# Wider value matmuls in a graph-attention and expert-layer kernel, and no matmuls on constants

## The chip, the cores and the metric

The kernel runs on one core of one Trainium2 chip. The metric is device time in microseconds of one execution, as the median of several. Five engines work side by side: PE (TensorE, the matmul array), DVE (VectorE), ACT (ScalarE), POOL (GpSimd) and SP (SyncE, which only issues transfers here). They meet through semaphores: an instruction may wait until a counter has reached a value, and may raise one when it ends. PE loads a stationary operand (a weight load, written PEld in the profile) and then moves the columns of a second operand past it; results land in PSUM, in banks of 512 fp32 columns for each of 128 partitions.

## The reference, cut to what matters

The input `x` holds 64 graphs of 128 nodes with 128 features, and an adjacency mask for each graph. The reference computes a graph attention layer and then a layer of eight experts of which each row uses two:

```
h = (layernorm(x) @ W.T) in 4 heads of 32
e = leaky_relu(a_src + a_dst.T), masked by adj, softmax over neighbours -> alpha
x = x + alpha @ h                                   # per head, 128x128 by 128x32
probs = softmax(layernorm(x) @ gate_w + gate_b); top 2 of 8
x = x + sum over the two experts of weight * (gelu(y @ W1 + b1) @ W2 + b2),  y = layernorm(x)
```

All of it is in fp32. The change touches `alpha @ h`.

## The kernel before

The attention part takes the 64 graphs in 16 groups of T = 4 graphs. A software pipeline of steps c runs over the groups; in one step PE works on one new group's projection, on the four heads of the current group, and on the gate and the routing sums of older groups. The order of PE's instructions is written out by hand in `step` (L680): in each of the four slots s of a step PE does `turn_unit` (four transposes of the probabilities p of one head, L614), `value_unit` (four matmuls of those transposed probabilities with h, L629) and `score_unit` (a 512-column mask matmul L598 and four small matmuls L601 that build the scores e). Between them stand `h_half` twice a step (the projection, L644), `turn_rows2` (L655), `gate_unit` (L662), the transposes of the score parts (L712) and `rank_unit` (L672 to L677).

Around PE one head travels like this: PE builds e; ACT applies a Relu (L461); DVE combines the two into z and its row minimum (L867); ACT takes the Exp (L473) into p; PE transposes p; ACT copies the result out of PSUM into pT (L447); PE multiplies pT with h. On ACT the order is also fixed: Exp of one head, copy of the head before, Relu of the next, with `h_half` (L496, scaling the projection into the tile h), the copy xn2T and the mask between.

The tile `h` has HS = 165 columns for each graph: five blocks of HD1 = 33, of which the first four hold the heads' 32 values and a column of ones (so that the value matmul also gives the softmax denominator), and the fifth holds the attention terms. `value_unit` reads the 33 columns of its own head and writes them into `pv_ps`, two PSUM banks with two graphs each, at `(t % 2 * H + hd) * HD1`. `normalise` (L914, DVE) divides by the denominators once all four heads of a group are done.

An fp32 matmul appears as two instructions in the profile, each with a weight load of its own; an fp32 transpose and a bf16 matmul appear as one.

PE also runs matmuls on a constant tile of ones, through `spin` (L569): 14 at the start of its program, 3 after the first matmul, and 5 after each of the two `h_half` of the first group. Nothing reads their results; each has 512 bf16 columns.

The expert part follows when all rows are routed: 155 units, each with an up matmul (L749), a Gelu on ACT and a down matmul (L760, L761), the rows of a tile having been gathered and transposed (L740) before.

Of the kernel before, what the change touches and what calls it, by code (L numbers as in the profile page):

```python
# [26 lines left out]
def bass_gat_moe_kernel(nc, x, xT, adj, w_rows, w_cols, att_cols, gate_w, gate_b, w1, b1, w2, b2,  # L27
# [5 lines left out]
    P = 128  # L33
    G = 64
    T = 4
    GROUPS = G // T
    H, HD = 4, 32
# [33 lines left out]
    HD1 = HD + 1  # L71
    HW = P + 2 * H
    HB = HD * (H + 1)
    HS = HD1 * (H + 1)
    SD = HD1 * H
    AHEAD = T * E
    TOTAL = AHEAD + T * PAIRS
    LOADS, RN, HN = 4, 4, 3
# [4 lines left out]
    with ctx:  # L83
        def sb(name, shape, dt=f32):
            return ctx.enter_context(nc.sbuf_tensor(name, shape, dt))

        def sem(name):
            return ctx.enter_context(nc.semaphore(name))
# [10 lines left out]
        ones = sb("ones", [P, P], bf16)  # L99
# [25 lines left out]
        h = [sb(f"h{i}", [P, T, HS]) for i in range(HN)]  # L125
# [9 lines left out]
        p = [sb(f"p{i}", [P, T, P]) for i in range(2)]  # L135
        pT = [sb(f"pT{i}", [P, T, P]) for i in range(2)]
# [44 lines left out]
        bank = [ctx.enter_context(nc.psum_tensor(f"bank{i}", [P, 512], f32)) for i in range(8)]  # L181
        e_ps, pT_ps, pv_ps = bank[0:2], bank[2:4], (bank[4], bank[6])
# [6 lines left out]
        pool_const, plan_in = sem("pool_const"), sem("plan_in")  # L189
# [8 lines left out]
        rs1_made, h_done, h_made, cols_made, rows_done = map(sem, ("rs1_made", "h_done", "h_made", "cols_made", "rows_done"))  # L198
# [47 lines left out]
        def real(q):  # L246
            return 0 <= q < GROUPS
# [6 lines left out]
        def unit(c, hd, back):  # L254

            i = hd - back
            q, hd = c - 1 + i // H, i % H
            return q, hd, q * H + hd
# [4 lines left out]
        class Listed:  # L263
# [5 lines left out]
            def word(self, u):  # L269

                b = u // BLOCK
                if b not in self.loaded:
                    _, self.loaded[b] = nc.values_load_multi_w_load_instructions(
                        table[0:1, b * WORDS:(b + 1) * WORDS], engines=[self.engine], min_val=0, max_val=2 ** 20 - 1,
                        skip_runtime_bounds_check_because="its fields are masked to their widths")
                return self.loaded[b][u % BLOCK // 2]
# [288 lines left out]
        def _(pe):  # L565
            mm, tr = nc.tensor.matmul, nc.tensor.transpose


            def spin(count, out=bank[0][:]):  # L569

                for _ in range(count):
                    n = out.shape[1] // P
                    mm(out, ones[:], ones[:].unsqueeze(1).broadcast_to([P, n, P]), start=True, stop=True)

            pe.wait_ge(pool_const, 2)
            spin(14)
            pe.wait_ge(weights_in, 16 * 3)
            pe.wait_ge(att_made, 1)
            mm(seven[:, 0:2 * H], w_raw[:], att[:], start=True, stop=True).then_inc(wu_ps, 1)
            spin(3)  # L580
            pe.wait_ge(const_made, 1)
            pe.wait_ge(pool_const, N_CONST)
            pe.wait_ge(wu_made, 2)
# [33 lines left out]
            def value_unit(c, hd):  # L617

                q, hd, u = unit(c, hd, 2)
                if not real(q):  # L620
                    return
                pe.wait_ge(pT_made, u + 1)
                for t in range(T):
                    if hd == 0 and t % 2 == 0:
                        pe.wait_ge(h_made, 2 * q + t // 2 + 1)
                        if q >= 1:
                            pe.wait_ge(outn_made, 2 * (q - 1) + t // 2 + 1)
                    at = (t % 2 * H + hd) * HD1
                    last = mm(pv_ps[t // 2][:, at:at + HD1], pT[hd % 2][:, t, :], h[q % HN][:, t, hd * HD1:(hd + 1) * HD1],  # L629
                              start=True, stop=True)  # L630
                last.then_inc(pv_done, 1)

            def h_half(q, half):

                if half == 0:
                    pe.wait_ge(xT_in[q % LOADS], 16 * (q // LOADS + 1))
                    if q >= 1:
                        pe.wait_ge(rows_made, q)
                    else:
                        pe.wait_ge(wu_made, 4)  # L640
                else:
                    pe.wait_ge(h_made, 2 * q + 1)
                for i in range(2):
                    last = mm(five[:, i * HB:(i + 1) * HB], xT_in_[q % LOADS][:, 2 * half + i, :], wu[:], start=True, stop=True)  # L644
                last.then_inc(h_done, 1)
                if q == 0:
                    spin(5)

            def turn_rows2(q):

# [14 lines left out]
            def rank_unit(q, v):  # L665
# [3 lines left out]
                if real(v):  # L669
                    pe.wait_ge(lg_read, v + 1)  # L670
                ahead, total = seven[:, AHEAD:TOTAL], seven[:, TOTAL:TOTAL + PAIRS]
                mm(ahead, before[:], member[:].rearrange("p t g -> p (t g)"), start=True, stop=False)  # L672
                for t in range(T - 1):
                    mm(seven[:, AHEAD + (t + 1) * PAIRS:TOTAL].rearrange("p (t g) -> p t g", g=PAIRS), ones[:],
                       member[:, t, :].unsqueeze(1).broadcast_to([P, T - 1 - t, PAIRS]), start=False, stop=(t == T - 2))
# [4 lines left out]
            def step(c):  # L680
# [3 lines left out]
                for s in range(H):  # L684
                    if s == 0:
                        score_unit(c, s)
                        if real(f):
                            h_half(f, 0)
                        turn_unit(c, s)
                        value_unit(c, s)  # L690
                        if real(v):
                            turn_rows2(v)
                    if s == 1:
                        turn_unit(c, s)
                        value_unit(c, s)
                        score_unit(c, s)
                        if real(f):
                            h_half(f, 1)
                    if s == 2:
                        turn_unit(c, s)  # L700
                        value_unit(c, s)
                        score_unit(c, s)
                        if real(v):
                            gate_unit(v)
# [23 lines left out]
            for i in range(HALF):  # L728
                mm(seven[0:1, 0:NU], codes[:, i:i + 1], listed[:, i, :], start=(i == 0), stop=False)
                last = mm(seven[0:1, 0:NU], codes[:, HALF:HALF + 1], listed[:, i, :], start=False, stop=(i == HALF - 1))  # L730
# [61 lines left out]
        def _(dve):  # L792
# [7 lines left out]
            for par in range(2):  # L800
                for side in range(2):

                    at = side * SIDE + 3 * (1 - side)
# [4 lines left out]
            for hd in range(H):  # L808
                part = slice(hd * HD, (hd + 1) * HD)
                last = dve.tensor_copy(att[part, :].rearrange("p (s h) -> p s h", s=2)[:, :, hd], att_raw[part, :])  # L810
# [60 lines left out]
            def split_sd(q):  # L871
# [7 lines left out]
                part = [place[:, :, :, :, i] for i in range(3)]  # L879
                sd = h[q % HN][:, :, SD:SD + 2 * H].rearrange("p t (s h) -> p s t h", s=2)  # L880
                rest = [sd_rest[:, i].rearrange("p s (t h) -> p s t h", t=T) for i in range(2)]
# [32 lines left out]
            def normalise(q):  # L914

                norm.start(q)
                dve.wait_ge(pv_done, H * (q + 1))
                whole = [pv_ps[i][:, 0:2 * H * HD1].rearrange("p (t h n) -> p t h n", t=2, h=H) for i in range(2)]
                for i in range(2):
                    norm.mark(dve.reciprocal(rden[:, 2 * i:2 * i + 2, :], whole[i][:, :, :, HD]))  # L920
                norm.wait()
                if q >= 1:
                    dve.wait_ge(x2_made, q)
                for i in range(2):
                    tt(outn[:, 2 * i:2 * i + 2, :].rearrange("p t (h n) -> p t h n", h=H), whole[i][:, :, :, 0:HD],
                       rden[:, 2 * i:2 * i + 2, :].unsqueeze(3).broadcast_to([P, 2, H, HD]), ALU.mult).then_inc(outn_made, 1)
                norm.end()
# [76 lines left out]
            def find_slots(q):  # L1004

                slots.start(q)
                dve.wait_ge(rank_done, q + 1)
                ahead = seven[:, AHEAD:TOTAL].rearrange("p (t g) -> p t g", t=T)
                slots.mark(tt(rank[:, 0], each(run[q % 2][:], PAIRS), ahead, ALU.add))
# [15 lines left out]
            def step(c):  # L1025
# [29 lines left out]
                if real(b):  # L1055
                    normalise(b)
# [19 lines left out]
            count, end_, start_, gap, some, begun, met = (seg[:, i, :] for i in range(7))  # L1076
# [157 lines left out]
```

## Time and profile before

| what | value |
|---|---|
| time, median of 3 runs | 600.53 us (600.15 to 601.68) |
| the profiled execution's own time | 602.39 us |
| its span | 600.6 us |
| PE busy | 503.3 us, 84% of the span |
| DVE, ACT, POOL busy | 323.8, 287.2, 257.1 us |
| mean granted TensorE clock | 0.66 of full speed |

The span is the time from the program's first instruction to its last in one profiled execution; that execution took 1.8 us more in all. The attention part fills the span from about 20 us to 385 us, the expert part from about 405 us on; between them the engines sort and list the work. "Granted clock" is the share of TensorE's full 2.4 GHz that the chip let through: 1.00 is 2.4 GHz, 0.50 is 1.2 GHz. In the 40 slices of the page each digit stands for 15 us. Busy time of PE is the union of its matmuls' spans, and says nothing of how many columns were moved in it.

### The profile page before, as it was taken

What the parts mean: (1) busy time and instruction counts of PE and PEld (TensorE: products, weight loads), DVE (VectorE), ACT (ScalarE), POOL (GpSimd) and SP (SyncE); (2) the same over time, 40 slices, a digit from 0 to 9 for tenths busy, and PEclk for the clock granted to TensorE, in tenths of its full rate; (3) what the DMA queues carried; (4) which work ended last, traced back from release to release, by engine and by line L of the source; (5) the groups of instructions that cost most, each with busy time, mean ns of one, the idle gap of its engine ahead of it and who ended that gap; (6) DMA issues with size and microseconds to landing.
All of it is one profiled execution on the core that took longest, in us unless ns stands there. A gap on an engine that the chain in (4) does not pass through costs nothing.

```text
span 600.6 us, 12917 instructions
## 1 busy us (share of the span) xinstructions
PE 503.3 (84%) x3141; PEld 447.6 (75%) x3165; DVE 323.8 (54%) x1774; ACT 287.2 (48%) x873; POOL 257.1 (43%) x309
## 2 busy tenths in 40 slices
PE   6598898898898898898898899416699999999995
PEld 3386787786786786786787689305599999999995
DVE  4344364563553653654554555854756666666553
ACT  2355535535634644644554555103256556566553
POOL 4101220531522522523513414665774777775443
PEclk9655555555555555555555555557799999999999
DMA  8401101101101101100000000111221111111110
GB/s 261 128 16 41 40 0 41 61 15 45 59 11 51 59 11 50 61 5 16 21 6 16 20 2 20 35 50 45 60 61 32 58 58 54 57 58 41 34 33 28
DMA packets 17351, 26.43 MB, mean 44 GB/s; under 512 B 5632, under 2 KB 10112, under 8 KB 17280
## 3 DMA queue, kind: packets, MB, share of 16 engines
q0 software_dynamic: 6144, 13.64, 7.3%
q1 hardware_dynamic: 10704, 11.82, 6.2%
q8 instruction: 30, 0.49, 0.3%
q14 instruction: 41, 0.34, 0.2%
q10 hardware_dynamic: 432, 0.13, 0.1%
HBM read 16.67 MB, written 8.91 MB: 43 GB/s over the span
## 4 chain that ended last, share of the span: by engine, by line
PE 68%; issue 11%; POOL 7%; ACT 5%; DVE 4%; DMA 2%; SPq 1%; DVEq 1%; POOLq 0%; ACTq 0%
PE bank L629 16%; PE bank L614 10%; PE bank L749 8%; PE bank L644 7%; PE bank L760 7%; PE bank L601 6%; POOL out L429 5%; PE bank L662 4%; ACT p L473 3%; PE bank L598 3%; PE bank L712 2%; PE bank L655 2%; POOL rows_by_pair L382 2%; PE bank L740 1%; ACT xn2T L447 1%
## 5 line engine op out<-in xcount | busy, mean ns | idle before, releaser
L867 DVE CUSTOM_DVE_ANT_0 z<-bank,w 128x128 f32<-128x128 f32 x256 | 59.0, 287 | 120.7 <-ACT w L461 120.7
L629 PEld LDWEIGHTS bank<-h,pT 128*128 128x128 f32 x512 | 117.1, 334 | 0.0
L749 PE MATMUL bank<-x_all,WS 128*128 x620 | 104.7, 293 | 9.3 <-issue 5.3
L629 PE MATMUL bank<-h,pT 128*128 128x33 f32 x512 | 112.3, 385 | 0.0
L614 PE MATMUL bank<-ident,p 128*128 128x128 f32 x256 | 69.0, 425 | 37.9 <-ACT p L473 37.9
L545 ACT ACTIVATE gT<-bank,WS 128x128 f32<-128x128 f32 x310 | 90.8, 372 | 18.7 <-PE bank L749 18.5
L760 PE MATMUL bank<-experts,gT 128*128 x620 | 96.7, 280 | 0.0
L749 PEld LDWEIGHTS bank<-x_all,WS 128*128 128x128 f32 x620 | 84.4, 198 | 13.3 <-issue 8.5
L1150 DVE SCALAR_TENSOR_TENSOR XR<-bank,XR 128x128 f32 x155 | 54.4, 351 | 68.5 <-PE bank L761 62.6
L388 POOL TENSOR_SCALAR var_eps<-R 128x4 f32<-128x4 f32 x16 | 3.7, 232 | 204.3 <-DVE R L840 204.3
L473 ACT ACTIVATE p<-z,nmax 128x128 f32<-128x128 f32 x256 | 81.3, 394 | 10.8 <-DVE nmax L867 10.8
L614 PEld LDWEIGHTS bank<-ident,p 128*128 128x128 f32 x256 | 51.4, 227 | 45.3 <-ACT p L473 44.6
L760 PEld LDWEIGHTS bank<-experts,gT 128*128 128x128 f32 x620 | 84.0, 197 | 0.0
L429 POOL DMA_INDIRECT out<-XR x64 | 62.6, 978 | 45.9 <-DVE XR L1150 36.7
L461 ACT ACTIVATE w<-bank 128x512 f32<-128x512 f32 x64 | 38.3, 598 | 88.8 <-PE bank L601 88.8
L420 POOL DMA_INDIRECT XR<-rows_by_pair,row_at x64 | 61.8, 965 | 25.7 <-issue 14.9
L382 POOL DMA_INDIRECT rows_by_pair<-R,slot_i x64 | 63.4, 991 | 17.9 <-issue 17.9
L496 ACT ACTIVATE h<-bank,rs 128x160 f32<-128x160 f32 x64 | 21.8, 391 | 79.4 <-PE bank L644 79.4
L554 ACT ACTIVATE x_all<-bank 128x128 f32<-128x128 f32 x64 | 17.8, 278 | 83.1 <-PE bank L740 83.1
L1132 DVE COPY WS<-experts 128x258 f32 x155 | 48.9, 317 | 1.0 <-DVE table L1124 1.0
L601 PE MATMUL bank<-rows 6*128 6x128 bf16 x256 | 38.5, 302 | 9.7 <-issue 8.3
L644 PE MATMUL bank<-wu,xT 128*128 128x160 f32 x128 | 44.6, 502 | 1.5 <-ACT h L496 0.9
(138 smaller groups left out, 703.9 us busy)
## 6 DMA issues: line engine op xcount, KB each, us to landing
x_all<-in_x SPq DMA_DIRECT2D x16, 256.0 KB, 2.6
xT<-in_xT SPq DMA_DIRECT2D x16, 256.0 KB, 2.9
experts<-in_w SPq DMA_DIRECT2D x2, 1024.0 KB, 8.5
adj_all<-in_adj SPq DMA_DIRECT2D x16, 64.0 KB, 2.8
rows_by_pair<-R,slot_i POOLq DMA_INDIRECT x64, 2.3
XR<-rows_by_pair,row_at POOLq DMA_INDIRECT x64, 2.5
out<-XR POOLq DMA_INDIRECT x64, 2.3
experts<-b_parts SPq DMA_DIRECT2D x24, 0.2 KB
```

What stands on the lines that cost most here:

```text
L382: pool.indirect_dma_start(rows_dram, bass.IndirectOffsetOnAxis(ap=slot_i[q % 2][:, t:t + 1], axis=0), R[q % RN][:, t, :].bitcast(i32), Non ...
L420: pool.indirect_dma_start(XR[:, t, :].bitcast(i32), None, rows_dram, bass.IndirectOffsetOnAxis(ap=row_at[:, t:t + 1], axis=0)).then_inc(ro ...
L429: pool.indirect_dma_start(out, bass.IndirectOffsetOnAxis(ap=XR[:, t, ID:ID + 1].bitcast(u32), axis=0), XR[:, t, 0:P], None).then_inc(y_out ...
L473: last = act.activation(p[hd % 2][:, t, :], z[hd % 2][:, t, :], ACT.Exp, scale=-1.0, bias=nmax[hd % 2][:, t:t + 1])
L545: last = act.activation(gT[u % RING][:, i, :], up_ps[u % UPS][:, i * P:(i + 1) * P], ACT.Gelu, bias=WS[u % RING][:, B1C + i:B1C + i + 1])
L601: last = mm(e_ps[hd % 2][:, t * P:(t + 1) * P], rows[q % 2][part, 0, t, :], rows[q % 2][part, 1, t, :], start=False, stop=(t == T - 1))
L614: last = tr(pT_ps[hd % 2][:, t * P:(t + 1) * P], p[hd % 2][:, t, :], ident[:])
L629: last = mm(pv_ps[t // 2][:, at:at + HD1], pT[hd % 2][:, t, :], h[q % HN][:, t, hd * HD1:(hd + 1) * HD1], start=True, stop=True)
L644: last = mm(five[:, i * HB:(i + 1) * HB], xT_in_[q % LOADS][:, 2 * half + i, :], wu[:], start=True, stop=True)
L749: last = mm(up_ps[u % UPS][:, i * P:(i + 1) * P], WS[u % RING][:, i * P:(i + 1) * P], tile, start=True, stop=True)
L760: mm(ps, gT[u % RING][:, i, :], parts[i], start=(i == 0), stop=False)
L867: last = dve.tensor_tensor_reduce(z[i][:, t, :], e_ps[i][:, t * P:(t + 1) * P], w[i][:, t, :], -1.0, FAR, ALU.add, ALU.min, nmax[i][:, t:t ...
```

## The change

In `value_unit` each matmul now reads up to H * HD1 = 132 columns of h from its own head's first column on, beyond its own 33: for head 0 all four heads' columns, for the later heads those of the heads after it, the attention terms, and columns of the next graph. The tile h of a group is read as one run of T * HS = 660 columns, so the last graph's matmul is cut to what is left: 99 columns for head 2 and 66 for head 3. The output starts at the head's own place, and each graph now has 256 PSUM columns (`OUT`) of its own, since head 3 writes columns 99 to 231. A later head overwrites the surplus that an earlier one left in its place; what lies beyond column 132 is not read. `normalise` picks the 132 columns out of each 256. The wait on `h_made` asks for both halves of the group's projection at once, since the columns may come from the next graph. And `spin` with its 27 matmuls is gone.

```
-            pe.wait_ge(pool_const, 2)
-            spin(14)
             pe.wait_ge(weights_in, 16 * 3)
             pe.wait_ge(att_made, 1)
             mm(seven[:, 0:2 * H], w_raw[:], att[:], start=True, stop=True).then_inc(wu_ps, 1)
-            spin(3)
...
                 pe.wait_ge(pT_made, u + 1)
+                values = h[q % HN][:].rearrange("p t n -> p (t n)")
                 for t in range(T):
                     if hd == 0 and t % 2 == 0:
-                        pe.wait_ge(h_made, 2 * q + t // 2 + 1)
+                        pe.wait_ge(h_made, 2 * (q + 1))
...
-                    at = (t % 2 * H + hd) * HD1
-                    last = mm(pv_ps[t // 2][:, at:at + HD1], pT[hd % 2][:, t, :], h[q % HN][:, t, hd * HD1:(hd + 1) * HD1],
+                    first = t * HS + hd * HD1
+                    wide = min(H * HD1, T * HS - first)
+                    at = t % 2 * OUT + hd * HD1
+                    last = mm(pv_ps[t // 2][:, at:at + wide], pT[hd % 2][:, t, :], values[:, first:first + wide],
                               start=True, stop=True)
...
-                if q == 0:
-                    spin(5)
...
-                whole = [pv_ps[i][:, 0:2 * H * HD1].rearrange("p (t h n) -> p t h n", t=2, h=H) for i in range(2)]
+                whole = [pv_ps[i][:].rearrange("p (t n) -> p t n", t=2)[:, :, 0:H * HD1].rearrange("p t (h n) -> p t h n", h=H)
+                         for i in range(2)]
```

PE's order at the start of its program, before the change (the tile `ones` is the constant, `wu,xT` the projection, `identb,cols` the transposes of the score parts):

```order
L573 MATMUL bank<-ones 128x512 x14
L579 MATMUL bank<-att,w_raw 128x8
L573 MATMUL bank<-ones 128x512 x3
L585 MATMUL bank<-wu_raw,centre 128x136
L586 MATMUL bank<-gw,centre 128x8
L644 MATMUL bank<-wu,xT 128x160 x2
L573 MATMUL bank<-ones 128x512 x5
L644 MATMUL bank<-wu,xT 128x160 x2
L573 MATMUL bank<-ones 128x512 x5
L712 MATMUL bank<-identb,cols 128x128 x8
```

and the same place after it:

```order
L572 MATMUL bank<-att,w_raw 128x8
L577 MATMUL bank<-wu_raw,centre 128x136
L578 MATMUL bank<-gw,centre 128x8
L639 MATMUL bank<-wu,xT 128x160 x4
L705 MATMUL bank<-identb,cols 128x128 x8
```

Only the matmuls on `ones` are gone; the others keep their order. PE's order in the middle of the attention part, from a group's first half of the projection on, before the change (`ident,p` transposes probabilities, `h,pT` is the value matmul, `ident,R` turns rows for the gate):

```order
L644 MATMUL bank<-wu,xT 128x160 x2
L614 MATMUL bank<-ident,p 128x128 x4
L629 MATMUL bank<-h,pT 128x33 x4
L655 MATMUL bank<-ident,R 128x128 x4
L614 MATMUL bank<-ident,p 128x128 x4
L629 MATMUL bank<-h,pT 128x33 x4
L598 MATMUL bank<-mask,identb 128x512
```

and after it:

```order
L639 MATMUL bank<-wu,xT 128x160 x2
L606 MATMUL bank<-ident,p 128x128 x4
L624 MATMUL bank<-h,pT 128x132 x3
L624 MATMUL bank<-h,pT 128x99
L648 MATMUL bank<-ident,R 128x128 x4
L606 MATMUL bank<-ident,p 128x128 x4
L624 MATMUL bank<-h,pT 128x132 x3
L624 MATMUL bank<-h,pT 128x66
L590 MATMUL bank<-mask,identb 128x512
```

Nothing has moved: there are as many matmuls as before in the same order, and only the columns of the value matmuls differ. The other engines keep their instructions and their order too.

## Rows read from the trace of the kernel before

**Rows 1.** The page: busy time by engine, and the granted clock in 40 slices.
```profile
PE 503.3 (84%) x3141; PEld 447.6 (75%) x3165; DVE 323.8 (54%) x1774; ACT 287.2 (48%) x873; POOL 257.1 (43%) x309
...
PEclk9655555555555555555555555557799999999999
```

**Rows 2.** Stretches: length, busy us of each engine, granted clock, DMA share, GB/s.
```profile
210.53:233.41 22.88, 19.75 (x103) 17.45 (x105) 11.71 (x83) 11.31 (x32) 7.93 (x10) 0.50 0.12 40
...
30.00:390.00 360.00, 309.46 (x1590) 271.28 (x1611) 187.32 (x1268) 176.41 (x479) 114.98 (x146) 0.50 0.09 29
410.00:415.00 5.00, 4.68 (x25) 4.64 (x26) 1.26 (x5) 2.16 (x8) 1.89 (x2) 0.57 0.15 44
415.00:420.00 5.00, 2.77 (x25) 2.35 (x23) 3.32 (x12) 1.83 (x8) 2.53 (x3) 1.00 0.09 26
425.00:430.00 5.00, 2.33 (x15) 2.07 (x15) 3.69 (x12) 1.42 (x5) 3.78 (x5) 0.79 0.21 62
435.00:440.00 5.00, 5.00 (x34) 4.86 (x34) 2.17 (x8) 1.97 (x8) 3.78 (x5) 0.68 0.21 61
```

**Rows 3.** PE in order of time, one attention step: start, us, what, [idle before <-releaser].
```profile
213.84 1.75 PE L629 MATMUL bank<-h,pT 128*128 128x33 f32 x8
...
217.91 1.44 PE L644 MATMUL bank<-wu,xT 128*128 128x160 f32 x4
219.14 1.06 PE L614 MATMUL bank<-ident,p 128*128 128x128 f32 x4
219.99 1.75 PE L629 MATMUL bank<-h,pT 128*128 128x33 f32 x8
221.56 1.09 PE L655 MATMUL bank<-ident,R 128*128 128x128 f32 x4
...
229.79 1.11 PE L614 MATMUL bank<-ident,p 128*128 128x128 f32 x4 [2.41 <-ACT p L473]
```

**Rows 4.** PE in order of time, start of the expert part.
```profile
413.23 1.06 PE L760 MATMUL bank<-experts,gT 128*128 x4
414.08 0.31 PE L761 MATMUL bank<-experts,ones 128*128 x1
...
415.35 0.61 PE L749 MATMUL bank<-x_all,WS 128*128 x4
415.80 0.61 PE L760 MATMUL bank<-experts,gT 128*128 x4
```

**Rows 5.** ACT in order of time, the same attention step.
```profile
227.42 0.68 ACT L496 ACTIVATE h<-bank,rs 128x160 f32<-128x160 f32 x2 [5.11 <-PE bank L644]
...
228.46 1.27 ACT L473 ACTIVATE p<-z,nmax 128x128 f32<-128x128 f32 x4
...
230.11 0.60 ACT L461 ACTIVATE w<-bank 128x512 f32<-128x512 f32 x1
...
231.71 1.28 ACT L473 ACTIVATE p<-z,nmax 128x128 f32<-128x128 f32 x4 [0.48 <-DVE nmax L867]
...
233.45 0.60 ACT L461 ACTIVATE w<-bank 128x512 f32<-128x512 f32 x1
```

**Rows 6.** The page's groups: busy us, mean ns of one, idle before.
```profile
L629 PEld LDWEIGHTS bank<-h,pT 128*128 128x128 f32 x512 | 117.1, 334 | 0.0
...
L629 PE MATMUL bank<-h,pT 128*128 128x33 f32 x512 | 112.3, 385 | 0.0
```

**Rows 7.** PE in order of time, the start.
```profile
1.19 4.89 PE L573 MATMUL bank<-ones 128*128 128x512 bf16 x14 [1.19 <-POOL ones L342]
...
12.65 0.81 PE L644 MATMUL bank<-wu,xT 128*128 128x160 f32 x4 [0.92 <-ACT h L496]
...
17.23 0.62 PE L712 MATMUL bank<-identb,cols 128*128 128x128 bf16 x8 [2.69 <-DVE cols L894]
19.25 0.60 PE L601 MATMUL bank<-rows 6*128 6x128 bf16 x4 [1.39 <-DVE rows L1066]
```

**Rows 8.** DVE in order of time, the start.
```profile
13.55 0.17 DVE L850 CAST b_parts<-b_raw 32x32 bf16<-32x32 f32 x1 [3.82 <-DMA b_raw<-in_b]
```

More of the change, by code:

```diff
@@ L75, in bass_gat_moe_kernel @@
     SD = HD1 * H
+    OUT = 2 * P
     AHEAD = T * E
@@ L566, in _ @@
             mm, tr = nc.tensor.matmul, nc.tensor.transpose
[L569 to L573, printed above, removed]
-            pe.wait_ge(pool_const, 2)
-            spin(14)
             pe.wait_ge(weights_in, 16 * 3)
```

## The prediction

> **What bounds the kernel now.** I read the page first: PE is busy for 84% of the span and no other engine for more than 54%, while the granted clock stands at 5 tenths from the third slice to the end of the attention part and at full speed through the expert part [rows 1]. So PE is the engine to look at, and in the attention part it runs at 1.2 GHz, the lower of its two levels. The stretches say the same: from 30 to 390 us PE is busy for 309.46 of 360 us at a clock of 0.50 [rows 2]. One step of the pipeline (one group of four graphs, 16 of them) is 22.88 us, of which DVE and ACT need 11.71 and 11.31 [rows 2]. PE in order of time shows one hole in a step that matters, 2.41 us in which it waits for ACT's Exp [rows 3]; that Exp stands behind ACT's scaling of h, which itself waited 5.11 us for PE [rows 5]. The other 20.5 us of the step are PE's own work, back to back.
>
> What the reader is to see next is where the clock changes. In the expert part it rises within 410 to 415 us, when PE is busy for 4.68 of 5 us, and again within 435 to 440, at 5.00 of 5; between the two it falls within 425 to 430, when PE is busy for 2.33 us [rows 2]. But a busy PE alone does not do it: the attention part is busy for 86% over 360 us, in runs of 20 us without a hole worth naming, and the clock never rises. The difference that I see is in what moves. The expert matmuls move 128 columns past each load; a value matmul moves 33 past a load of 128 columns, and its load takes 334 ns in the mean, longer than the columns can need [rows 6]. The busy time of the value matmuls is thus mostly that of loads. The Trainium skill (TensorE: Matmul & The Clock Gate, Part 1, "What's actually happening") says that a busy PE releases the clock. Read as the busy time of the page, the attention part speaks against it: 309.46 of 360 us and 0.50; by that reading the change would alter nothing in the clock.
>
> **The change part by part.**
>
> Columns. 256 value matmuls (512 instructions) grow from 33 to 132 columns; per group one of the 16 is cut to 99 and one to 66. Their price at 1.2 GHz: eight value instructions now take 1.57 us (219.99 to 221.56), or 0.196 each; four transposes with 128 columns take 0.85 us (219.14 to 219.99), or 0.213 each [rows 3], as do the expert matmuls with 128 columns at the same clock, 413.23 to 414.08 for four [rows 4]. Scaled to 132 columns that is 0.219, so a unit of eight takes 1.75 instead of 1.57 us, 0.18 more; four units a step make 0.7 us, and 64 units 11.5, less some 1 us for the cut ones: 11 us if the clock stays. Bounds: zero, if the load hides the columns; 0.307 an instruction, as with the 160-column projection (1.23 us for four [rows 3]), which would be 64 x 8 x 0.111 = 57 us. I take 11, as the 128-column rows are nearest.
>
> Clock. What a full clock gives back is read from the expert part: four 128-column instructions take 0.85 us before the rise and 0.45 after it (415.35 to 415.80) [rows 4]. PE's 20.5 us of a step plus 0.7 become 10.6, with the hole of 2.41 about 13.0. Then another chain is late: ACT's Relu, DVE's z, ACT's Exp and copy, Relu of the next head. Where PE does not hold it, it goes round in 3.34 us (Relu at 230.11, Exp at 231.71 after waiting for DVE, next Relu at 233.45 [rows 5]), so four heads need 13.4 us. Besides, ACT has the two halves of h with a small copy behind each, 1.04 us from 227.42 to 228.46 [rows 5] and somewhat less the other time: 15.1. For PE work that this chain must wait out I add 0.9 and take 16.0 us a step, between 13.0 (PE alone) and 23.6 (no gain). A step at full clock saves 22.9 - 16.0 = 6.9 us, one at half clock costs 0.7.
>
> How many steps. The first few run at half clock until it rises; and at full clock PE has some 10 us of work in 16 and its hole, so that the clock may fall as it did within 425 to 430, and rise again when the stream is dense. I count 13 of 16 steps as fast: 13 x 6.9 = 90 saved, 3 x 0.7 = 2 lost.
>
> The constants. The 27 matmuls on ones stand where PE waits anyhow: the first 14 end at 6.1 us (1.19 + 4.89), when the weights are still being prepared; those of the first group lie ahead of a projection at 12.65 that still waits 0.92 us for ACT, and ahead of transposes at 17.23 that wait 2.69 us for DVE [rows 7]. So their removal gives nothing. It costs the full clock at the start. The projection's second half at 12.65 would come some 1 us later, and DVE's conversion waits until 13.55 for a transfer of b2 [rows 8] with other work behind it, so that is covered; the transposes and the first scores, 0.62 and 0.60 us at 17.23 and 19.25 [rows 7], are not, and cost 0.4 us. If the cover failed, 2 us.
>
> Waits and DVE. The wait on both halves of h at a group's first value matmul asks for a projection made a step earlier; it ends at once. The reciprocals and products on DVE touch as many elements as before, at another stride: nothing. No transfer moves.
>
> Sum against the profiled execution: 602.4 - 90 + 2 + 0.4 = 515. That execution is 1.9 us above the median of 600.53, so in terms of medians 513 us.
>
> **The rivals.**
>
> B, the clock rises only now and then. Transposes may not keep it up. A step has six sets of them, 5.1 us (0.85 each [rows 3]), and the longest run of plain matmuls, from the value unit at 213.84 to the transposes at 219.14 [rows 3], is 5.3 us with the narrow routing sums in it. For it: no stretch here shows a rise on transposes. Against it: the stretch 410 to 415 has some too, and rose. With 5 of 16 steps fast: 602.4 - 34.5 + 7.7 + 0.4 - 1.9 = 574, from 551 (8 fast) to 597 (2). The Trainium skill (TensorE: Matmul & The Clock Gate, Part 4) says that a transpose does not count as a busy PE in the same way and does not bring the full clock; by that rule this rival is the likelier one, and no run here shows transposes alone for long enough.
>
> C, slower: the clock does not rise at all. Then the 0.18 us on each of the 64 value units stands on PE, the engine that sets the step, and nothing gives it back: 602.4 + 11 + 0.4 - 1.9 = 612, from 603 to 615. It decides if the stream after the change, with its transposes, score matmuls on six rows, 8-column gate and hole of 2.41 us between the wide value units, is still of the kind that left the clock at 0.50 for 360 us. For it: 360 us of a busy PE at 0.50. Against it: the value unit then moves as many columns for each load as the expert matmuls that raised the clock.
>
> D, no difference: the columns hide behind the loads and the clock stays, or one fast step pays for the columns: 599 to 602.
>
> E, the change does more than I take: the clock rises at once, never falls, and the chain on ACT closes at 15.1 us or less: 602.4 - 16 x 7.8 - 1.5 = 476.
>
> **How the numbers follow.** Forecast 0.50, its own range 485 to 545 (16 fast steps of 16.0 us give 490 and of 15.7 us 485; 9 of them give 544); B 0.26; C 0.16; D 0.05; E 0.03. About 0.3% is what a measurement of this kernel can tell from no change. Faster is the forecast, B and E less the edge of B: 0.78; same 0.05, slower 0.17. The range of 8 in 10 runs from 482, below which E lies, to 604, above which most of C lies: 0.03 and 0.16 are left out.
>
> **What would show it.** Right: digits of 9 in the granted clock in most slices of the attention part, steps of about 16 us, value instructions at some 0.11 us each, and a DVE and an ACT that PE waits for. B would show a clock that changes every few steps. C would show 5 in all slices, steps of 23.6 us and value instructions at 0.22. If the clock is full and the step is still above 18 us, my chain on ACT and DVE is too short, and the releaser of PE's transposes names what I missed. At the start, the transposes of the score parts should begin within 1 us of 17.2.

## The result and the profile after

The changed kernel takes 529.03 us in the median (523.85 to 530.34) against 600.34 for the kernel before: a ratio of 0.880, 95% interval 0.873 to 0.886, so faster. The forecast was 513 us with a range of 482 to 604. The profiled execution took 530.28 us, its span 528.4. Here and below a time is the median of all executions of a kernel, while a ratio and its interval are of its fast ones, so that the two can differ by up to 1%.

The page of the changed kernel, busy time by engine and granted clock in 40 slices of 13.2 us, answers to [rows 1]:

```profile
PE 417.1 (79%) x3115; PEld 366.1 (69%) x3138; DVE 328.4 (62%) x1774; ACT 284.6 (54%) x873; POOL 257.7 (49%) x309
...
PEclk9998888678888778995787865596999999999999
```

PE lost 86 us of busy time though it moves more columns; DVE, ACT and POOL are within 5 us of where they were. The row of 5s is gone, but the digits of 9 that I had forecast for most slices are not there: 6 to 8 means a clock that goes up and down within a slice. (The first three digits are no full clock: the records of the clock begin at its first change, here at 34.7 us, and what lies before counts as 1.00. The first value unit, at 30.16 us, takes 1.97 us, the time that it takes at half clock further down.)

Stretches of the changed kernel, columns as in [rows 2]; two steps from one hole of PE to the next, the attention part from the first rise to the last fall, and the stretches around one fall:

```profile
34.70:307.70 273.00, 219.76 (x1535) 183.17 (x1556) 180.87 (x1203) 168.21 (x465) 109.86 (x140) 0.82 0.12 37
154.10:167.80 13.70, 10.40 (x94) 8.55 (x92) 10.02 (x71) 8.64 (x26) 5.30 (x6) 1.00 0.15 47
167.80:178.00 10.20, 9.84 (x57) 8.20 (x56) 5.23 (x30) 3.72 (x10) 2.70 (x5) 0.50 0.07 26
150.64:167.40 16.76, 13.45 (x104) 10.98 (x105) 12.52 (x83) 11.22 (x32) 8.00 (x11) 0.90 0.16 53
167.40:187.02 19.62, 16.19 (x102) 13.35 (x105) 12.52 (x83) 11.14 (x32) 7.98 (x11) 0.74 0.14 46
```

The clock is at 0.82 in the mean over the attention part, where it was 0.50. Steps take 16.76 and 19.62 us here, by the share of full clock in each; the twelve from the hole that ends at 60.56 us to the one at 277.42 take 18.07 in the mean instead of 22.86 (from 69.92 to 344.23 in the kernel before). The rows that bound these twelve steps, and the first expert matmul, before:

```profile
69.92 1.11 PE L614 MATMUL bank<-ident,p 128*128 128x128 f32 x4 [2.41 <-ACT p L473]
...
344.23 1.11 PE L614 MATMUL bank<-ident,p 128*128 128x128 f32 x4 [2.41 <-ACT p L473]
...
410.32 2.05 PE L749 MATMUL bank<-x_all,WS 128*128 x8 [0.53 <-ACT x_all L554]
```

and after:

```profile
60.56 0.66 PE L606 MATMUL bank<-ident,p 128*128 128x128 f32 x4 [2.41 <-ACT p L474]
...
277.42 1.11 PE L606 MATMUL bank<-ident,p 128*128 128x128 f32 x4 [2.41 <-ACT p L474]
...
337.92 2.04 PE L742 MATMUL bank<-x_all,WS 128*128 x8 [0.52 <-ACT x_all L555]
```

The first expert matmul comes 72.4 us earlier. Of these, 9.4 us are gained before the twelve steps, 57.4 in them, and 5.6 between the last hole and the expert part, which itself is as it was.

PE in order of time, what answers to [rows 3]; the last part of a step at full clock, up to the hole behind which the clock falls, and a value unit of the next step, at half clock:

```profile
156.09 1.07 PE L624 MATMUL bank<-h,pT 128*128 128x132 f32 x8
156.99 0.21 PE L665 MATMUL bank<-member,before 128*128 128x112 bf16 x1
...
164.18 0.81 PE L639 MATMUL bank<-wu,xT 128*128 128x160 f32 x4
167.40 0.78 PE L606 MATMUL bank<-ident,p 128*128 128x128 f32 x4 [2.41 <-ACT p L474]
...
193.22 1.97 PE L624 MATMUL bank<-h,pT 128*128 128x132 f32 x8
194.97 0.28 PE L665 MATMUL bank<-member,before 128*128 128x112 bf16 x1
```

A value unit from its start to the next matmul takes 0.90 us at full clock (156.09 to 156.99) and 1.75 at half (193.22 to 194.97): the 0.11 an instruction and the 1.75 of the working. The hole of 2.41 us before the second head's transposes is still there, to the hundredth, and right behind it, at 167.8 us, the clock falls.

ACT around that hole, which answers to [rows 5]:

```profile
165.02 0.68 ACT L497 ACTIVATE h<-bank,rs 128x160 f32<-128x160 f32 x2 [2.00 <-PE bank L639]
165.59 0.60 ACT L448 ACTIVATE xn2T<-bank 128x512 f32<-128x512 f32 x1
166.07 1.28 ACT L474 ACTIVATE p<-z,nmax 128x128 f32<-128x128 f32 x4
```

PE waits for the Exp, which stands behind the scaling of h and the copy xn2T; ACT itself waited 2.00 us for PE's projection. A faster PE makes this chain no shorter: from the scaling to PE's transposes it is 2.38 us here (165.02 to 167.40) and was 2.37 (227.42 to 229.79 in [rows 5] and [rows 3]).

PE at the start, which answers to [rows 7]:

```profile
12.86 1.44 PE L639 MATMUL bank<-wu,xT 128*128 128x160 f32 x4 [1.46 <-ACT h L497]
16.50 1.03 PE L705 MATMUL bank<-identb,cols 128*128 128x128 bf16 x8 [2.20 <-DVE cols L887]
```

The projection runs at half clock (1.44 us instead of 0.81) and the transposes of the score parts still wait 2.20 us for DVE, so the missing clock is covered up to there.

### The profile page after: what moved, and what is told of

Its sections match the earlier page's. It is cut to its first block, busy times and chain, and to the rows that moved or that the text cites. A ratio compares the mean times of both kernels' runs of the same rounds, so it can differ in the third digit from the quotient of the medians.

```text
span 528.4 us, 12864 instructions
## 1 busy us (share of the span) xinstructions
PE 417.1 (79%) x3115; PEld 366.1 (69%) x3138; DVE 328.4 (62%) x1774; ACT 284.6 (54%) x873; POOL 257.7 (49%) x309
## 4 chain that ended last, share of the span: by engine, by line
PE 55%; issue 14%; ACT 13%; POOL 7%; DVE 5%; DMA 2%; SPq 1%; DVEq 1%; ACTq 0%; POOLq 0%
PE bank L624 12%; PE bank L742 9%; ACT p L474 9%; PE bank L753 8%; PE bank L606 7%; POOL out L430 5%; PE bank L593 4%; PE bank L655 4%; PE bank L639 3%; PE bank L705 2%; PE bank L590 2%; POOL rows_by_pair L383 2%; PE bank L733 2%; ACT xn2T L448 1%; ACT h L497 1%
## 5 line engine op out<-in xcount | busy, mean ns | idle before, releaser
L624 PE MATMUL bank<-h,pT 128*128 128x132 f32 (+2 forms) x512 | 90.0, 332 | 0.0
L606 PE MATMUL bank<-ident,p 128*128 128x128 f32 x256 | 49.7, 327 | 49.3 <-ACT p L474 49.1
L624 PEld LDWEIGHTS bank<-h,pT 128*128 128x128 f32 x512 | 82.1, 240 | 2.2
L606 PEld LDWEIGHTS bank<-ident,p 128*128 128x128 f32 x256 | 33.3, 165 | 59.6 <-ACT p L474 59.5
L448 ACT ACTIVATE pT<-bank 128x512 f32<-128x512 f32 x64 | 37.3, 583 | 0.1
L754 PE MATMUL bank<-experts,ones 128*128 x155 | 34.6, 224 | 0.0
```

Source lines behind the costliest of these rows:

```text
L606: last = tr(pT_ps[hd % 2][:, t * P:(t + 1) * P], p[hd % 2][:, t, :], ident[:])
L624: last = mm(pv_ps[t // 2][:, at:at + wide], pT[hd % 2][:, t, :], values[:, first:first + wide], start=True, stop=True)
```

## The experiments

My theory: the columns moved raise the clock, the constants did nothing, and the clock falls again because of the hole. The rivals: the constants or the waits matter; transposes do not count; the clock falls because PE has too little to do anywhere.

**The two parts alone.** The wide matmuls with the ones put back:

```
...
+            pe.wait_ge(pool_const, 2)
+            spin(14)
...
+            spin(3)
...
+                if q == 0:
+                    spin(5)
```

> The wide value matmuls with the 27 matmuls on ones put back. Theory (the columns alone brought the gain, the ones stood in waits): the same as the changed kernel, 524 to 531 us, the clock full from about 5 to 18 us and then changing every step as in the changed kernel. Rival (taking the ones away helped): above 533 us, or (they held the clock up): below 520 us.

Measured 526.25 us, ratio to before 0.875 (0.869 to 0.880), which overlaps the changed kernel's interval. And the kernel before with the ones taken away (the opposite edit):

> Value matmuls of 33 columns as before, only the matmuls on ones are taken away. Theory: 599 to 602 us, the clock at half from the start to the expert part. Rival (the ones matter by themselves): off from 600.3 by more than 2 us.

Measured 601.0 us, ratio 1.001 (0.999 to 1.003). Its clock has no record before the expert part, so the half clock is read from durations: four transposes from 219.04 to 219.89, a value unit from there to 221.46, as in [rows 3].

```profile
219.04 1.06 PE L611 MATMUL bank<-ident,p 128*128 128x128 f32 x4
219.89 1.75 PE L626 MATMUL bank<-h,pT 128*128 128x33 f32 x8
221.46 1.09 PE L650 MATMUL bank<-ident,R 128*128 128x128 f32 x4
```

The whole gain is that of the wide matmuls; the constants were worth nothing that can be measured.

**The number of columns.** At most 66, and at most 99, in place of 132:

```
-                    wide = min(H * HD1, T * HS - first)
+                    wide = min(2 * HD1, T * HS - first)      # and 3 * HD1
```

> The changed kernel with at most 66 columns in each value matmul. Theory (the columns moved past each load raise the clock): it rises seldom, 550 to 600 us, and a value instruction at half clock costs no more than the 0.213 us of its load. Rival (it is the order, the wait on both halves or the PSUM places, not the number of columns): 524 to 531 us as with 132.

> The changed kernel with at most 99 columns in each value matmul. Theory: between the widths 66 and 132 in time and in the share of the attention part at full clock, 530 to 565 us. Rival (not the number of columns): 524 to 531 us.

Measured 565.41 (ratio 0.943, 0.939 to 0.947) and 551.95 us (0.919, 0.911 to 0.927; its executions took 545.09 to 556.78, all of them between those of 66 and of 132 columns). With 33 columns at 600 and 132 at 529 that is a ladder, and the clock makes it: from first rise to last fall of the attention part it is 0.67 with 66 columns and 0.76 with 99 (the first figure after the five busy times is the clock):

```profile
42.60:332.00 289.40, 244.26 (x1466) 211.86 (x1486) 166.90 (x1155) 161.14 (x443) 103.42 (x132) 0.67 0.11 34
```

```profile
32.90:312.00 279.10, 230.84 (x1518) 196.06 (x1538) 172.28 (x1170) 166.02 (x459) 103.39 (x132) 0.76 0.11 35
```

The order, the waits and the PSUM places are the same in all three, so it is the columns.

**Transposes.** The kernel before, 33 columns, with each set of transposes done twice:

```
-                for t in range(T):
+                for t in range(2 * T):
+                    t = t % T
                     last = tr(pT_ps[hd % 2][:, t * P:(t + 1) * P], p[hd % 2][:, t, :], ident[:])
```

> The kernel before (33 columns) with each of the four transposes of the probabilities of a head done twice, the second over the first. Theory (columns moved raise the clock, transposes too): the clock rises in the attention part and changes as in the changed kernel, 530 to 575 us. Rival (transposes do not count, as in rival B of the prediction): the clock stays at half and 64 times 0.85 us are added on PE, 650 to 656 us.

Measured 578.83 us (569.89 to 582.31), ratio 0.953 (0.947 to 0.960): more work in the same order, and faster. The median is 4 us above the range that I gave, and one of the four executions is inside it; all are far from the 650 of the rival. In PE's order of time, here that of the longest execution, the clock rises at 147.8 us, within the value unit that follows eight transposes; the stretches show the two levels on either side, and the whole.

```profile
145.46 1.91 PE L615 MATMUL bank<-ident,p 128*128 128x128 f32 x8
147.17 1.30 PE L630 MATMUL bank<-h,pT 128*128 128x33 f32 x8
```

```profile
86.40:332.00 245.60, 207.42 (x1409) 183.05 (x1433) 146.29 (x983) 134.74 (x372) 90.22 (x114) 0.75 0.11 34
...
137.60:147.80 10.20, 9.28 (x49) 8.62 (x49) 5.45 (x32) 4.71 (x12) 3.62 (x5) 0.50 0.19 67
147.80:158.00 10.20, 8.04 (x71) 6.67 (x72) 6.92 (x51) 6.41 (x20) 4.33 (x5) 1.00 0.08 21
```

With the value matmuls left narrow, only transposes were added; the clock went from 0.50 to 0.75 from 86 us on. The hole of 2.41 us is still there in each step (it ends at 138.52 and at 159.03), so the clock did not rise because a wait had gone. So fp32 transposes do count towards the clock, and rival B's reason falls; that they raise it with no other matmul between them, this run does not show. (The Trainium skill, TensorE: Matmul & The Clock Gate, Part 4, says that the full clock does not engage for transposes; here adding nothing but transposes brought it, 0.75 in the mean instead of 0.50.)

**The hole filled.** The changed kernel, with ones moved where PE waits for ACT:

```
                 last.then_inc(h_done, 1)
+                if half == 1:
+                    for _ in range(5):
+                        mm(pT_ps[1][:], ones[:], ones[:].unsqueeze(1).broadcast_to([P, T, P]), start=True, stop=True)
```

> The changed kernel with five matmuls of 512 columns on ones put into PE's wait for ACT in each step, right after the second half of the projection (1.07 us at full clock, 2.13 at half, in a hole of 2.41). Theory (the clock falls because of that hole): the clock stays up through nearly the whole attention part, steps of 15.3 to 16 us instead of 18.1, 485 to 497 us. Rival (it falls because PE has too little to do at full clock anywhere in the step): falls go on elsewhere, 520 to 535 us.

Measured 510.19 us, ratio 0.847 (0.845 to 0.849). The clock holds as the theory said, at 0.96 from 29 to 288 us; the time is 13 us above what I gave, since a full-clock step is 16.34 us (from one gate unit to the next, 127.08 to 143.42) where I had put 15.3 to 16, and the few falls that are left make other steps 17.8. Five of these six falls come at another, shorter wait, some 0.94 us for DVE's score parts: the one at 145.15 us lies inside the wait of the first row below the stretch.

```profile
29.10:288.00 258.90, 208.77 (x1633) 165.13 (x1655) 181.70 (x1214) 170.93 (x474) 109.08 (x140) 0.96 0.13 40
```

```profile
145.41 1.03 PE L708 MATMUL bank<-identb,cols 128*128 128x128 bf16 x8 [0.94 <-DVE cols L890]
...
155.91 0.81 PE L639 MATMUL bank<-wu,xT 128*128 128x160 f32 x4
156.56 1.24 PE L643 MATMUL bank<-ones 128*128 128x512 bf16 x5
159.14 0.66 PE L606 MATMUL bank<-ident,p 128*128 128x128 f32 x4 [1.33 <-ACT p L474]
```

The ones lie within the same 2.4 us (1.24 and 1.33 of waiting, less an overlap): they shorten no wait, and still 19 us go. That is the clock alone, so what PE does or leaves undone in the hole is what brought it down. The ones both end idle time and move columns there; the next edits take the hole away without them.

**The hole taken away.** ACT's second half of h and xn2T behind the Exp that PE waits for, in the changed kernel and in the one with 33 columns:

```
                     exp_unit(c, s)
+                    if s == 2:
+                        second_half()      # h_half(f, 1) and xn2T, no longer at s == 1
                     pT_unit(c, s)
```

> The changed kernel with ACT's second half of h and the copy xn2T moved behind the next head's Exp, which is what PE waits for in its hole. Theory: the hole shrinks from 2.41 us to under 1, the clock falls less often, steps of 15 to 16.5 us, 485 to 505 us. Rival (the chain Relu, z, Exp, copy on ACT and DVE sets the step, and the wait turns up at the next head): 520 to 530 us.

> The kernel before with the same move on ACT. Theory: the clock stays at half through the attention part, the hole of 2.41 us goes and nothing else is late, since PE sets the step: 20.5 us a step, 562 us. Rival (the hole turns up elsewhere in the step): 590 to 600 us. If the clock rises without the hole: below 545 us.

Measured 499.21 us (ratio 0.828, 0.825 to 0.831) and 579.02 (0.964, 0.962 to 0.966). The first met its expectation; the second did not give the 38 us, because the wait came back one place further on, as 0.89 us before the value unit, which now waits for the copy pT. PE in order of time, first of the 132-column version (its profiled execution took 507.87 us), then of the 33-column one:

```profile
138.60 0.66 PE L609 MATMUL bank<-ident,p 128*128 128x128 f32 x4 [0.37 <-ACT p L474]
140.13 1.17 PE L627 MATMUL bank<-h,pT 128*128 128x132 f32 x8 [0.87 <-ACT pT L448]
```

```profile
107.67 1.92 PE L632 MATMUL bank<-h,pT 128*128 128x33 f32 x8 [0.89 <-ACT pT L447]
```

2.41 less 0.89 is 1.5 us, and 16 steps of that are 24 us, against 22.6 measured (601.58 for the kernel before in the same series, less 579.02).

**What the reordered kernel still loses.** Four matmuls on ones in those 0.87 us (after `turn_unit` at s == 2, into `e_ps[1]`), and, without ones, up to 165 columns:

```
-                    wide = min(H * HD1, T * HS - first)
+                    wide = min(HS, OUT - hd * HD1, T * HS - first)
```

> The reordered kernel (ACT's second half of h behind the next Exp) with four matmuls of 512 columns on ones at the place where PE now waits 0.87 us for the copy pT (0.85 us at full clock, 1.7 at half). Theory (what that kernel still loses against its full-clock step of 14.4 us it loses by falls of the clock in its thin places): the clock holds for most of the attention part, steps near 14.5 us instead of 16.4, 470 to 485 us. Rival (the falls come from somewhere else in the step, or the ones delay the value unit): 492 to 510 us.

> The reordered kernel with value matmuls of up to 165 columns (157 for the last head) instead of 132. Theory: more columns keep the clock up longer at no cost at full clock, where PE waits anyhow, but 0.055 us more an instruction at half clock: 485 to 497 us. Rival (at 132 the loads are already covered, and wider columns only lengthen PE's work): 500 to 515 us.

Measured 479.92 us (ratio 0.801, 0.796 to 0.806) and 490.43 (0.815, 0.810 to 0.821), both within what the theory gave. The clock of the first is 0.99 from 28.3 to 257 us. Its step from transposes to transposes takes 14.38 us (140.88 to 155.26), as a full-clock step of the reordered kernel does without the ones (138.60 to 152.98); what that kernel had lost beyond it was the clock, not the wait.

**A place without a wait.** The same two ACT instructions behind the third head's Relu:

```
                     if s > 0:
                         relu_unit(c, s)
+                    if s == 2:
+                        second_half()
```

> The changed kernel with ACT's second half of h and the copy xn2T one place further back, behind the Relu of the third head. Theory: both PE's hole of 2.41 us and the 0.87 us wait for pT go, and the two instructions lie beside DVE's z: full-clock steps below 14.4 us, 475 to 497 us. Rival (the projection's late end delays the split of the score parts on DVE and so the scores of the next group): 498 to 515 us.

Measured 477.54 us, ratio 0.798 (0.794 to 0.801), with no matmul on constants: faster than both kernels, and not to be told apart from the version filled with ones, whose interval overlaps. In PE's order of time no wait above 0.5 us is left in the step shown, and from one gate unit to the next (L658, 154.89 to 168.87) it takes 13.98 us; the clock is at 0.98 from the first rise to 255 us.

```profile
152.31 0.66 PE L609 MATMUL bank<-ident,p 128*128 128x128 f32 x4 [0.37 <-ACT p L474]
153.28 1.14 PE L627 MATMUL bank<-h,pT 128*128 128x132 f32 x8 [0.31 <-DVE outn L922]
...
154.89 1.06 PE L658 MATMUL bank<-gwc,xn2T 128*128 128x8 f32 x8
...
160.72 0.66 PE L609 MATMUL bank<-ident,p 128*128 128x128 f32 x4 [0.46 <-ACT p L474]
...
168.87 1.06 PE L658 MATMUL bank<-gwc,xn2T 128*128 128x8 f32 x8
```

```profile
29.70:255.00 225.30, 189.48 (x1553) 153.82 (x1575) 174.21 (x1207) 168.56 (x469) 109.80 (x140) 0.98 0.14 47
```

And the same with 33 columns (`wide = HD1`):

> The fastest version (ACT's second half of h behind the third head's Relu) with value matmuls of 33 columns again. Theory (the order on ACT alone gives back the hole of 2.41 us and no more, since the clock stays at half without the columns): steps of 20.5 us instead of 22.9, 600 - 16 x 2.4 = 562 us. Rival (without a hole the narrow stream is enough for the clock): below 540 us. If the wait turns up elsewhere again, as with the first reordering at 33 columns: 575 to 582 us.

Measured 561.78 us, ratio 0.936 (0.933 to 0.939). The clock stays at half but for one rise near the start of the profiled execution, 0.51 in the mean, though PE is busy for 95% of the stretch:

```profile
30.00:340.00 310.00, 295.46 (x1558) 263.46 (x1580) 190.20 (x1223) 173.62 (x470) 110.33 (x140) 0.51 0.10 34
```

So the order alone is worth 39 us at 33 columns and 51 at 132, and the columns are worth 71 in the old order and 84 in the new one. Each makes the other worth more: without the hole the columns hold the clock, and at full clock the hole is what brings it down.

## Why the prediction was right, and where it was off

- **What bounds the kernel:** right. PE at half clock set the step, and its busy time was that of loads. With 33 columns and 95% of busy time the clock still stayed down; with 132 it rose.
- **The price of the columns at half clock:** right, 1.75 us a unit forecast and measured.
- **The clock's gain in a step:** the right mechanism. I had 16.0 us for a step at full clock, set by the chain on ACT and DVE and the hole; it takes 16.34 with the hole filled by ones. A PE twice as fast thus gained 29% of a step. That it came out so close is in part luck: the 0.9 us that I added for PE's work had no row, and the 15.1 of the chain is no floor, since a step takes 13.98 once ACT's two instructions are moved.
- **How many steps, the term that was mis-sized:** I had counted 13 of 16 steps as fast, 17.4 us in the mean; they take 18.07. Hardly a step is fast as a whole: PE's order of time shows the hole thirteen times from 60 to 278 us, and each time the clock falls within 1.5 us of its end. The prediction named the hole as a reason for falls, but took them for exceptions. Twelve steps at 0.65 us are 8 of the 15 us between the sum (515) and the profiled execution (530). The other 7 are in the ends: there the sum had four more such steps, 22 us gained, and the rows show 15 (9.4 ahead of the first of the thirteen holes and 5.6 behind the last). What holds up the ends, beside the half clock up to 34.7 us, is not traced.
- **The constants:** right, nothing lost and nothing gained that can be measured. The 0.4 us at the start is there, from the start of the score parts' transposes to DVE's copy behind them (1.07 us, 16.50 to 17.57, where it was 0.66, 17.23 to 17.89), but in this execution the transfer from `in_b` came 0.7 us earlier, and DVE's work behind it set the start.
- **The rivals:** C (no rise) fell to the page, D and E to the time. B was right that the clock does not hold and wrong on the reason: it is not the transposes, since more of them raised the clock, but the wait.

## What to carry to other kernels

Read the granted clock beside the busy time of PE: a PE that is busy at half clock is worth a look at how many columns move past each weight load, since columns that cost little behind the loads can bring the clock. Whether it is columns for each load that count, or columns in a given time, these runs do not tell apart. Then look for the one wait in each period behind which the clock falls; moving two instructions of another engine gave another 51 us here, more than the wait of 2.4 us a step is worth by itself (39 us). When such a wait is moved, look where it comes back: the first place gave it back in part, the second did not.

## What the runs showed of the hardware

- Narrow value matmuls kept PE busy for 95% of 310 us at a granted clock of 0.51; the same program with 132 columns ran at 0.98.
- Doubling the fp32 transposes, and nothing else, brought the clock from 0.50 to 0.75 in the mean and made a kernel with more work 23 us faster (601.58 to 578.83).
- The clock fell at each of thirteen waits of 2.41 us, within 1.5 us of their ends, and, where that wait was filled, now and then at one of 0.94 us.
- The granted clock's records begin at its first change, and the profile counts what lies before as full: the run without ones at 33 columns shows a mean clock of 0.98 over its span and takes 601 us. Durations of a known shape (0.85 us from the start of four fp32 transposes to the next matmul at half clock) tell the truth there.
